# Every second edge tile of three destination tiles as one fp32 product with the raw gathered rows

**Profile.** One profiled execution on the slowest core, in us unless ns is written; L12 is line 12 of the kernel. 1 busy time (PEld: TensorE's weight loads), 2 busy tenths in 40 slices (PEclk: granted clock), 3 DMA queues, 4 the chain that ended last, 5 costly groups with the idle time before them and its releaser, 6 DMA issues.

```text
span 3352.2 us, 60968 instructions
## 1 busy us (share of the span) xinstructions
PE 3165.9 (94%) x20577; PEld 2979.1 (89%) x20577; DVE 2146.2 (64%) x3917; ACT 1319.1 (39%) x2473; POOL 917.5 (27%) x969
## 2 busy tenths in 40 slices
PE   6998999999998999999998999999998988899998
PEld 6886778888887989999997999999997887899997
DVE  7898556667687631116877720126778866499998
ACT  1354233333323121114445511114446530488885
POOL 1103634454545320004545500004546400000000
PEclk9999999999998999999998999999999989899997
DMA  3134344323222353337776653337777610400001
GB/s 83 46 96 133 112 134 103 77 61 109 56 51 68 85 159 102 104 88 238 243 242 217 205 151 95 104 94 244 240 235 234 201 70 3 82 23 15 21 17 47
DMA packets 166617, 392.60 MB, mean 117 GB/s; under 512 B 34819, under 2 KB 103984, under 8 KB 166410
## 3 DMA queue, kind: packets, MB, share of 16 engines
q0 software_dynamic: 47200, 173.39, 17.2%
q1 hardware_dynamic: 81726, 153.75, 16.3%
q10 hardware_dynamic: 37484, 62.75, 6.1%
HBM read 290.42 MB, written 99.38 MB: 116 GB/s over the span
## 4 chain that ended last, share of the span: by engine, by line
PE 73%; DVE 13%; issue 5%; ACT 4%; DMA 2%; SPq 1%; DVEq 1%; ACTq 0%; POOL 0%; POOLq 0%
PE bank L776 10%; PE bank L2023 10%; PE bank L2025 10%; PE bank L2024 10%; PE bank L1065 6%; PE bank L1879 4%; PE bank L798 4%; PE bank L1949 4%; DVE arena L856 3%; PE bank L1085 3%; PE bank L870 3%; PE bank L887 2%; PE bank L2108 2%; DVE arena L862 2%; DMA arena<-y_late,idx_slot 1%
## 5 line engine op out<-in xcount | busy, mean ns | idle before, releaser
L2023 PE MATMUL bank<-w_hi,xT_hi 128*125 128x384 f32 x1920 | 651.0, 339 | 0.0
L2025 PE MATMUL bank<-w_hi,xT_lo 128*125 128x384 f32 x1920 | 649.4, 338 | 0.0
L2024 PE MATMUL bank<-w_lo,xT_hi 128*125 128x384 f32 x1920 | 649.4, 338 | 0.0
L1681 ACT COPY arena<-bank 125x384 f32<-125x384 f32 x320 | 153.7, 480 | 794.4 <-PE bank L2025 767.1
L932 POOL DMA_INDIRECT arena<-y_early,edges x204 | 229.7, 1126 | 837.6 <-DMA y_late<-arena 321.4
L1006 DVE SCALAR_TENSOR_TENSOR row_lo<-arena,edges,row_hi 128x768 fp32r<-128x768 f32 x300 | 304.0, 1013 | 123.9 <-ACT row_hi L975 84.1
L2486 DVE CAST w_hi<-w_raw 128x2304 fp32r<-128x2304 f32 x35 | 48.0, 1373 | 518.3 <-PE bank L2025 512.1
L850 ACT ACTIVATE arena<-arena,low 125x1250 f32<-125x1250 f32 x170 | 227.7, 1340 | 330.4 <-DVE low L862 330.4
L2023 PEld LDWEIGHTS bank<-w_hi,xT_hi 128*125 128x125 f32 x1920 | 357.2, 186 | 0.0
L2024 PEld LDWEIGHTS bank<-w_lo,xT_hi 128*125 128x125 f32 x1920 | 356.9, 186 | 0.1
L2025 PEld LDWEIGHTS bank<-w_hi,xT_lo 128*125 128x125 f32 x1920 | 356.8, 186 | 0.1
(11 more groups left out here) (378 smaller groups left out, 6495.1 us busy)
## 6 DMA issues: line engine op xcount, KB each, us to landing
y_early<-arena SPq DMA_DIRECT2D x200, 180.0 KB
w_raw<-in_L_gnn_W_dram ACTq DMA_DIRECT2D x30, 1152.0 KB, 6.4
arena<-own_mask_d SPq DMA_DIRECT2D x50, 585.9 KB
y_late<-arena SPq DMA_DIRECT2D x120, 180.0 KB
h_d<-arena ACTq DMA_DIRECT2D x40, 250.0 KB
arena<-in_L_gnn_W_dram SPq DMA_DIRECT2D x5, 1536.0 KB, 10.5
arena<-h_d ACTq DMA_DIRECT2D x30, 250.0 KB
arena<-s_d SPq DMA_DIRECT2D x11, 585.9 KB
```

Source lines behind the costliest of these rows:

```text
L2023: pe.matmul(b, xT_hi[:, k, v], w_hi[:, h, k], start=(k == 0), stop=False)
L2024: pe.matmul(b, xT_hi[:, k, v], w_lo[:, h, k], start=False, stop=False)
L2025: ins = pe.matmul(b, xT_lo[:, k, v], w_hi[:, h, k], start=False, stop=(k == KD - 1))
```

**Timings so far.**

| | before |
|---|---|
| median of 3 runs | 3341.98 us (3338.81 to 3344.88) |
| profiled execution, its time | 3353.95 us |
| its span | 3352.2 us |
| busy PE / PEld / DVE / ACT / POOL | 94% / 89% / 64% / 39% / 27% |
| 1797 to 1807 us: PE / DVE / ACT / POOL busy of 10 us | 6.14 / 7.08 / 6.51 / 8.17 us |
| 1850 to 1880 us: PE / DVE / ACT / POOL busy of 30 us | 30.00 / 24.50 / 18.79 / 17.97 us |
| one VectorE pass for lo (L1006), mean | 1.01 us |
| one ScalarE pass for hi (L986), mean | 0.94 us |

**Reference program.**

```python
def _rgcn_conv(x, src, dst, etype, W, root, b):
    num_nodes = x.shape[0]
    num_rel = W.shape[0]
    x_src = x[src]
    seg = dst * num_rel + etype
    sums = jax.ops.segment_sum(x_src, seg, num_segments=num_nodes * num_rel)
    cnt = jax.ops.segment_sum(jnp.ones((src.shape[0],), dtype=x.dtype), seg, num_segments=num_nodes * num_rel)
    mean = sums / jnp.maximum(cnt, 1.0)[:, None]
    mean = mean.reshape(num_nodes, num_rel, -1)
    out = jnp.einsum('nri,rio->no', mean, W)
    return out + x @ root + b
```

**Modification.**

`WHOLE = 3`: in the sums of d = 0, 1 and 2, the tiles of odd k are no longer split into hi and lo. ScalarE copies only the 128 edge weights, VectorE writes a one-hot times the weight in fp32 (`whole_pick`), and TensorE multiplies that with the raw gathered rows in plain fp32, two matmuls of 384 columns in place of four. Since TensorE then reads the slot itself, every gather of y_late into an odd slot also waits for `slot_used` of the tile before in that slot; the loop of GpSimd has this wait for all ten destination tiles.

```diff
@@ -83,6 +83,7 @@
     GROUPS = -(-E // 256) + NT
     OVER = -(-max(GROUPS - HIDE, 3) // 3)
     BODIES = max(OVER + NT, 1 + E // (GT * 128) + NT) + 1
+    WHOLE = 3
     NPASS = GT * (HB + 1 + E // (GT * 128) + NT)
     assert NPASS >= GT * (HB + OVER + NT)
     DUMMY = (NPASS + GT) * 128
@@ -380,6 +381,7 @@
 
 
         gathered = cut(0, GT, D)
+        whole_pick = cut(GT * D, GT, P + 3)[:, :, 0:P]
         bias_row = cut(0, D, parts=P)
         y_stage = cut(w_at + 6 * HW, 4, HD, parts=P)
         assert w_at + 2 * HW >= W2_SET[1] and w_at + 4 * HW <= S_ROW and w_at + 5 * HW >= S_ROW + N
@@ -943,10 +945,13 @@
             past = runs[NT] + 1 if c else 0
             done = runs[NT] + HB if c else 0
 
-            def body(j, y):
+            def body(j, y, whole=False):
                 for k in range(GT):
                     pool.wait_ge(idx_ready, (j + past) * GT + (k + 1))
                     pool.wait_ge(tile_ready, (j + done) * GT + ((HB - 1) * GT + k + 1))
+                    if whole and k % 2:
+
+                        pool.wait_ge(slot_used, (j + done) * GT + ((HB - 1) * GT + k + 1))
                     settle(pool)
                     gather(pool, k, y, idx_slot[:, k:k + 1])
 
@@ -955,7 +960,7 @@
             for i in range(4):
                 pool.wait_ge(y_stored[i], 32 * (R * 2 * NT // 4 * (c + 1) + 1))
             with pool.Fori(runs[0], runs[NT]) as j:
-                body(j, y_late)
+                body(j, y_late, True)
 
         def place_of(j, k):
             return nc.s_assert_within(j * GT + (HB * GT + k), 0, NPASS - 1, skip_runtime_bounds_check_because="the last body ends within the table")
@@ -977,12 +982,15 @@
         def sum_act(act, c, runs, between):
             past = bodies_before(runs, c)
 
-            def body(j, ring):
+            def body(j, ring, whole=False):
                 for k in range(GT):
                     act.wait_ge(row_landed[k], (j + past + (HB + 1)) * 16)
                     settle(act)
                     next_index(act, k, order_idx[:, bass.ds(place_of(j, k) + GT, 1), IDX_AT])
                     act.wait_ge(slot_used, (j + past) * GT + (HB * GT - ring + k + 1))
+                    if whole and k % 2:
+                        act.copy(w_slot[:, k:k + 1], order[:, bass.ds(place_of(j, k), 1), W_AT]).then_inc(high_ready, 1)
+                        continue
                     act.activation(hi_slot[k % ring], gathered[:, k], ACT.Copy, scale=order[:, bass.ds(place_of(j, k), 1), W_AT]).then_inc(high_ready, 1)
 
             with act.Fori(0, runs[0]) as j:
@@ -994,7 +1002,7 @@
             settle(act)
             for d in range(NT):
                 with act.Fori(runs[d], runs[d + 1]) as j:
-                    body(j, GT)
+                    body(j, GT, d < WHOLE)
                 between(d)
 
         def make_tile(dve, k, before, free, dst, w, hi, lo):
@@ -1024,8 +1032,14 @@
         def sum_dve(dve, c, runs, last_split, take, between):
             past, groups = bodies_before(runs, c), groups_before(runs, c)
 
-            def tile(j, k, ring):
+            def tile(j, k, ring, whole=False):
                 at = place_of(j, k)
+                if whole and k % 2:
+                    dve.wait_ge(slot_used, (j + past) * GT + (HB * GT - ring + k + 1))
+                    dve.wait_ge(high_ready, (j + past) * GT + (HB * GT + k + 1))
+                    dve.tensor_scalar(whole_pick[:, k], iota_row[:, 0:P], order[:, bass.ds(at, 1), DST_AT], w_slot[:, k:k + 1],
+                                      op0=ALU.is_equal, op1=ALU.mult).then_inc(tile_ready, 1)
+                    return
                 make_tile(dve, k, (j + past) * GT + (HB * GT + k), (j + past) * GT + (HB * GT - ring + k + 1),
                           order[:, bass.ds(at, 1), DST_AT], order[:, bass.ds(at, 1), W_AT], hi_slot[k % ring], lo_slot[k % ring])
 
@@ -1050,13 +1064,19 @@
             for d in range(NT):
                 with dve.Fori(runs[d], runs[d + 1]) as j:
                     for k in range(GT):
-                        tile(j, k, GT)
+                        tile(j, k, GT, d < WHOLE)
                 if d:
                     dve.wait_ge(sum_made, c * NT + d)
                     take(d - 1)
                 between(d)
             dve.wait_ge(sum_made, (c + 1) * NT)
             take(NT - 1)
+
+        def pe_whole(pe, k, at):
+
+            for h in range(2):
+                ins = pe.matmul(bank[at + h][0:P, 0:HD], whole_pick[:, k], gathered[:, k, h * HD:(h + 1) * HD], start=False, stop=False)
+            ins.then_inc(slot_used, 1)
 
         def pe_tile(pe, k, at, hi, lo, first, last):
 
@@ -1106,7 +1126,11 @@
                 with pe.Fori(runs[d], runs[d + 1]) as j:
                     for k in range(GT):
                         pe.wait_ge(tile_ready, (j + past) * GT + (HB * GT + k + 1))
-                        pe_tile(pe, k, SUM_BANKS[d % 3], hi_slot[k], lo_slot[k], False, False)
+                        if d < WHOLE and k % 2:
+                            pe.wait_ge(row_landed[k], (j + past + (HB + 1)) * 16)
+                            pe_whole(pe, k, SUM_BANKS[d % 3])
+                        else:
+                            pe_tile(pe, k, SUM_BANKS[d % 3], hi_slot[k], lo_slot[k], False, False)
                 for h in range(2):
                     ins = pe.matmul(bank[SUM_BANKS[d % 3] + h][0:P, 0:HD], zeros[0:1, 0:P], zeros[0:1, 0:HD], start=False, stop=True)
                 ins.then_inc(sum_made, 1)
```

**Predicted.** The prediction took TensorE as busy without a gap in the steady part, with tile 0's sum waiting for gathers. Losses of 3, 6 and 1.8 us made 11 us a convolution, 22 for two: 3363 us, range 3344 to 3382.

**Effect.** The kernel now needs 1.2% more time.

The changed kernel takes 3388.29 us (median of 4 runs, 3375.08 to 3393.59) beside 3342.47 us (4 runs, 3338.81 to 3344.88). The ratio is 1.0121, with a 95% interval of 1.0103 to 1.0140: slower by some 34 to 47 us; the medians lie 45.8 us apart. The traced execution of the change has a span of 3391.9 us, that of before 3352.2.

A forecast was written before the change was run, and what follows sets the result against it.

The forecast's parts named there:

- gathers that are held back: GpSimd's gathers: the one into slot 1 waits for TensorE's second product, about 1 us of signalling; those behind wait too.
- Destination tiles 0 to 2: Sums per convolution: tile 0 3 us later, tile 1 6 us more (ending after about 16), tile 2 1.8 us.
- The price of the fp32 product: TensorE, odd tiles: two fp32 halves at 0.65 us each, 1.3 us against 0.70; the slot is free only afterwards.
- Later tiles have about 7 us of root products to cover the late gathers, so nothing or little.: Sums after destination tile 2: root products on TensorE hide the late gathers, costing nothing or little.
- The other side, 3332 us: Odd slots set the pace; spared passes cut tile 0's sum from 31 to 26 us; faster by over 0.2%: chance 0.12.

**Why the prediction was wrong.**

The prediction was slower, 3363 us with a range of 3344 to 3382; 3388.29 us was measured. It forecast about 21 us of loss and the ratio gives 40. The direction was right, and so was the mechanism, gathers that are held back; the sum was too small, because it let them cost next to nothing from destination tile 3 on.

The main cause is the wait that the change adds on GpSimd. A gather into an odd slot may now go out only when TensorE has multiplied the tile before in that slot; before the change the slot was free as soon as VectorE had read it. So gathers no longer run ahead during TensorE's root products. With that wait alone in the old kernel, all products left as they were, it took 3387.43 us against 3352.28 before on that chip (ratio 1.0097, 1.0075 to 1.0119). With the fp32 products alone, on TensorE, and no wait, it took 3356.21 us (ratio 1.0013, 0.9998 to 1.0029).

- *Destination tiles 0 to 2, forecast 3, 6 and 1.8 us a convolution.* The traces of before and after have 3.2 and 4.4 us for tile 0 (first and second convolution), 7.6 and 7.7 for tile 1, 1.8 and 1.8 for tile 2: 26.3 us in both where 22 were forecast. This step held nearly: the held gathers for tile 1's second body left from 2.9 us after its sum began, and it ended after 17.6 us where 16 were forecast.
- *The price of the fp32 product, forecast 1.3 us against 0.70.* An odd and an even tile took 2.00 us together, as forecast. One fp32 matmul of 384 columns takes 0.65 us by the 40 products elsewhere in the old kernel, a split one a quarter of 0.70. The Trainium skill's page "FP8 and Floating Point Precision", under "TensorE Precision Notes", says that true FP32 takes four passes through the array; the trace comes near it, with 3.7 times the time of a split matmul.
- *"Later tiles have about 7 us of root products to cover the late gathers, so nothing or little."* This is the step that failed. The wait stands in the gathers of all ten destination tiles. Tiles 3 to 8 have the root products ahead and lost 0 to 1.6 us each, 6.4 us in both convolutions. Tile 9 has none: root products are made for the tile two ahead, so no root products lie between tile 8's sum and tile 9's, and the held gathers leave only while tile 8 is multiplied, or after it. From tile 8's close to tile 9's went from 5.4 to 11.7 us in the first convolution and from 7.8 to 18.3 in the second. Tile 9 lost 16.8 us in both, and tiles 3 to 9 together 23.3, against a forecast of about none. With the wait taken from the gathers of these tiles (but for tile 3's first body), the seven took 152.3 us beside 151.8 before, and the kernel 3369.52 us (ratio 1.0064).
- *What was not forecast at all: some of the loss is given back.* The load of adjacency blocks for the next layer starts at the last root product, ahead of the last two sums, and the old kernel waited 9.9 us for it. With the longer sums 1.7 us of this wait are left, and that stage is 10.7 us shorter. So 49.6 us in the sums became about 39. The ratio gives 40, but parts of the trace that the change does not touch moved by up to 10 us either way, so the close agreement is in part luck.
- *The other side, 3332 us: the spared passes of ScalarE and VectorE shorten the round of the odd slots, and tile 0's sum takes 26 us in place of 31.* This did not come: tile 0's sums take 68.8 us in both convolutions, before 61.3. Whether the spared passes win anything back is not shown. In the old kernel with the wait alone, which keeps all passes, the sums of tiles 0 and 1 take 125.4 us, after the change 117.9, although its products cost more. But TensorE's granted clock differed too: in the first convolution it was 0.82 and 0.76 in these two sums with the wait alone, 1.00 and 0.90 after the change.

**What to carry to other kernels.**

When an operand is used raw in place of a copy, its buffer is freed by the last reader instead of the copier: look at what was prefetched in that gap, not only at the work spared. Put such a wait only on the buffers that need it (here that brought back 19 us by the ratios, though the kernel stayed slower than before), and follow it to the last trip of the loop: work that hides it in every other trip may be missing there. A delay ahead of a stage that waits for a load is partly given back; that a gain there would be partly lost in the same way was not tried here.

**What the runs showed of the hardware.**

At the end of the second convolution the held gathers, which GpSimd issues, met the load of the next layer's adjacency blocks, which SyncE issues, and their median time to landing doubled, from 5.2 us before to 10.4. In the first convolution, where no such load runs, the same held gathers landed in 4.8 us. The Trainium skill's page "DMA: Bandwidth & Descriptors", under "Issuing engines are not separate DMA queues", says that transfers of all issuing engines run on the same 16 DMA engines and interleave; the trace agrees, by the landing times with and without the load.

TensorE's clock fell in the held sums of tile 9 as well, behind idle gaps:

```profile
1932.00:1942.10 10.10, 8.01 (x27) 5.97 (x26) 7.31 (x14) 6.18 (x12) 2.69 (x2) 0.66 0.39 142
2699.90:2715.00 15.10, 8.55 (x25) 5.92 (x26) 7.82 (x15) 5.99 (x12) 1.18 (x2) 0.67 0.50 166
```

These are windows of the trace after the change: us, length, busy time of PE, PEld, DVE, ACT and POOL, then the granted clock as a share of 2.4 GHz, the DMA share and GB/s. The mean granted clock is 0.66 and 0.67, between the levels of 1.2 and 2.4 GHz; in the same sums before it was 1.00. In the second convolution a pair of matmuls shows 0.51 us at 2691.45, ahead of the gaps, and 1.00 us at 2707.49, behind them. So the sum paid for the wait and then for slower products. That the gaps alone brought the clock down is not shown: in tile 0's sum after the change TensorE was busy 26.7 of 34.4 us, and the granted clock was 1.00.
